# Key pages stored features outermost and gathered as a transposed tile

## The diff under test

The cache is laid out as two arrays before the launch: keys as pages of 128 features by 32 keys, values as pages of 32 keys by 128 numbers. Each page is now two transfers of 16 KB, one that writes 128 partitions by 32 keys into `kraw`, and one that writes 32 partitions by 128 numbers into `vraw`. The four key transposes of a step are dropped, and both parts of the keys are split from `kraw` in SBUF. ScalarE's split waits for the transfers and the scores of the step before; the reload of a buffer waits for the low part of the keys.

```diff
 def load():
     for j, page in enumerate(pages, first):
-        sp.dma_start(kv[PSIZE * (j % PPT):PSIZE * (j % PPT + 1), j // PPT, :],
-                     t["kv"][bass.ds(hk, 1), bass.ds(page, 1)].rearrange("a b t n -> (a b t) n")
-                     ).then_inc(s_kv, 16)
+        sp.dma_start(shared.kraw[p][:, PSIZE * j:PSIZE * (j + 1)],
+                     t["k_pages"][bass.ds(hk, 1), bass.ds(page, 1)].rearrange("a b d n -> (a b d) n")
+                     ).then_inc(shared.s_kv[p], 16)
+        sp.dma_start(shared.vraw[p][PSIZE * (j % PPT):PSIZE * (j % PPT + 1), j // PPT, :],
+                     t["v_pages"][bass.ds(hk, 1), bass.ds(page, 1)].rearrange("a b t n -> (a b t) n")
+                     ).then_inc(shared.s_kv[p], 16)
...
-                    load = load_pages(nc, sp, t, shared, b, hk, kv[p], s_kv[p])
-                    sp.wait_ge(ev["kc_put"], st.past())
+                    load = load_pages(nc, sp, t, shared, b, hk, p)
+                    sp.wait_ge(ev["kc_lo"], st.past())
                     sp.wait_ge(ev["v_out"], st.past())
...
                     if kt >= 2:
                         pe.wait_ge(ev[f"pt_lo_out{kt - 2}"], st.past(-1))
-                    elif st.has(0, STEPS):
-                        pe.wait_ge(ev["kn_lo" if kt else "kc_lo"], st.past())
+                    elif kt and st.has(0, STEPS):
+                        pe.wait_ge(ev["kn_lo"], st.past())
...
-                if st.has(1, STEPS):
-                    pe.wait_ge(s_kv[st.parity(1)], st.loads(1, NPP))
-                    pe.wait_ge(ev["pt_lo_out4"], st.past(-1))
-                    for c in range(CT):
-                        last = nc.tensor.transpose(ring[0][:, c * 128:(c + 1) * 128], kv[i1][:, c, 0:D], ident[:, :])
-                    last.then_inc(ev["kc_put"], 1)
...
-                    act.wait_ge(ev["kc_put"], st.past())
-                    nc.scalar.copy(kt_hi[:, 0:L], ring[0][:, :]).then_inc(ev["kc_hi"], 1)
+                    act.wait_ge(s_kv[st.parity()], st.loads(0, 2 * NPP))
+                    act.wait_ge(ev["s_put3"], st.past(-1))
+                    nc.scalar.copy(kt_hi[:, 0:L], kraw[i0][:, :]).then_inc(ev["kc_hi"], 1)
...
-                    nc.vector.tensor_tensor(kt_lo[:, 0:L], ring[0][:, :], kt_hi[:, 0:L].bitcast(F32), ALU.subtract).then_inc(ev["kc_lo"], 1)
+                    nc.vector.tensor_tensor(kt_lo[:, 0:L], kraw[i0][:, :], kt_hi[:, 0:L].bitcast(F32), ALU.subtract).then_inc(ev["kc_lo"], 1)
...
-    kv = np.concatenate([a["L1_cond_k_cache"], a["L1_cond_v_cache"]], 3).transpose(2, 0, 1, 3)
+    k_pages = a["L1_cond_k_cache"].transpose(2, 0, 3, 1)
+    v_pages = a["L1_cond_v_cache"].transpose(2, 0, 1, 3)
```

More of the change, by code:

```diff
@@ L130 @@
 ATTENTION_EVENTS = {
-    "pe": f"proj q_put kc_put kn_put wo_done {names('s_put', G)} {names('pt_put', KT)} {names('pv', KT)}",
+    "pe": f"proj q_put kn_put wo_done {names('s_put', G)} {names('pt_put', KT)} {names('pv', KT)}",
     "act": f"qkv_out sq_out o_hi_out q_hi kc_hi kn_hi w_hi_out {names('exp', G)} {names('pt_hi_out', KT)}",
@@ L157, in split3, with load_pages @@
     return done
-def load_pages(nc, sp, t, shared, b, hk, kv, s_kv, first=0, n=NPP):
+def load_pages(nc, sp, t, shared, b, hk, p, first=0, n=NPP):
     _, pages = nc.values_load_multi_w_load_instructions(
@@ L326, in body @@
                     u, quarter = divmod(st.value, B // 2) if st.fixed else (1, p)
-                    load_pages(nc, sp, t, shared, u, 0, shared.kv[u], shared.s_kv[u], NPP // 4 * quarter, NPP // 4)()
+                    load_pages(nc, sp, t, shared, u, 0, u, NPP // 4 * quarter, NPP // 4)()
                 if st.fixed and st.value == B - 1:
@@ L627, in attention @@
     ident, attn, w_hi, w_lo = shared.ident, shared.attn, shared.w_hi, shared.w_lo
-    kv, x1t, rope, mask = shared.kv, shared.x1t, shared.rope, shared.mask
+    kraw, vraw, x1t, rope, mask = shared.kraw, shared.vraw, shared.x1t, shared.rope, shared.mask
     s_kv, s_x1t, s_rope, s_mask = shared.s_kv, shared.s_x1t, shared.s_rope, shared.s_mask
@@ L950, in body @@
                 if st.has(1, STEPS):
-                    pool.wait_ge(s_kv[st.parity(1)], st.loads(1, NPP))
+                    pool.wait_ge(s_kv[st.parity(1)], st.loads(1, 2 * NPP))
                     pool.wait_ge(ev["pv4"], st.past(-1))
                     st.hold()
-                    nc.gpsimd.tensor_copy(v_hi[i1][:, 0:CT, :], kv[i1][:, :, D:2 * D])
+                    nc.gpsimd.tensor_copy(v_hi[i1][:, 0:CT, :], vraw[i1][:, :, :])
                     nc.gpsimd.tensor_copy(v_hi[i1][:, CT, :], qkv[:, WP - D:WP]).then_inc(ev["v_hi_out"], 1)
                     pool.wait_ge(ev["v_hi_out"], st.past(1))
-                    nc.gpsimd.tensor_tensor(v_lo[i1][:, 0:CT, :], kv[i1][:, :, D:2 * D],
+                    nc.gpsimd.tensor_tensor(v_lo[i1][:, 0:CT, :], vraw[i1][:, :, :],
                                             v_hi[i1][:, 0:CT, :].bitcast(F32), ALU.subtract)
@@ L1272, in __init__ @@
         self.w_hi, self.w_lo = (sb(n, [128, 2 * WCOLS], F32R) for n in ("w_hi", "w_lo"))
-        self.kv = [sb(f"kv{p}", [128, CT, 2 * D]) for p in two]
+        self.kraw = [sb(f"kraw{p}", [128, L]) for p in two]
+        self.vraw = [sb(f"vraw{p}", [128, CT, D]) for p in two]
         self.x1t = [sb(f"x1ts{p}", [128, 2 * CH * S], F32R) for p in two]
@@ L1361 @@
         "weights": weights,
-        "kv": kv,
+        "k_pages": k_pages,
+        "v_pages": v_pages,
         "scales": row(a["L1_ffn_scales"]),
```

## The computation

```python
q = _rope(_rmsnorm(q, q_norm_w), pos)
k = _rope(_rmsnorm(k, k_norm_w), pos)
kc = k_cache[block_table].reshape(bsz, L, HK, D)
vc = v_cache[block_table].reshape(bsz, L, HK, D)
k_all = jnp.concatenate([kc, k], axis=1)
v_all = jnp.concatenate([vc, v], axis=1)
...
scores = jnp.einsum('bqhd,bkhd->bhqk', q, k_all) * SCALE
scores = jnp.where(valid[:, None, None, :], scores, -1e+30)
probs = jax.nn.softmax(scores, axis=-1)
o = jnp.einsum('bhqk,bkhd->bqhd', probs, v_all)
```

## Baseline

| | |
|---|---|
| median of 3 executions | 1382.06 us (1380.61 to 1387.44) |
| profiled execution, span from the first to the last instruction | 1373.2 us |
| mean granted TensorE clock | 0.983 |
| PE busy, whole span | 1268.1 us (92%) |
| DVE busy, whole span | 1205.4 us (88%) |
| PE / DVE / ACT / POOL busy in the 200 us from 600 to 800 us | 192.71 / 187.07 / 113.86 / 94.58 us |
| DMA in the same stretch | 108 GB/s, engines busy 35% |
| page transfers | 1024, of 32.0 KB |

### One profiled run, no edit

The page is one execution under the profiler, slowest core; times in us unless marked ns, Lnnn a source line. Parts: engine busy times, 40 slices in busy tenths (PEclk is TensorE's granted clock), DMA queues, the critical chain, the costliest instruction groups (busy, mean ns, idle before and its releaser), DMA issues. The chain is left out here.

```text
span 1373.2 us, 31676 instructions
## 1 busy us (share of the span) xinstructions
PE 1268.1 (92%) x7192; PEld 1059.4 (77%) x7192; DVE 1205.4 (88%) x2426; ACT 718.9 (52%) x1378; POOL 629.1 (46%) x643
## 2 busy tenths in 40 slices
PE   5986899999999999999999999999999999999876
PEld 2755788888888888888888888888888888888654
DVE  5656899999999999999999999999999999999656
ACT  3223555555555555655555555555555655555442
POOL 3354454444444544444455444445444444454036
PEclk9997999999999999999999999999999999999999
DMA  6784333333333333333233333332333333332012
GB/s 241 279 296 136 100 108 111 111 110 113 114 97 92 111 110 111 110 115 109 94 99 110 110 110 113 115 97 92 110 111 111 110 115 110 93 98 68 1 31 93
DMA packets 97722, 156.57 MB, mean 114 GB/s; under 512 B 21913, under 2 KB 54810, under 8 KB 96674
## 3 DMA queue, kind: packets, MB, share of 16 engines
q1 hardware_dynamic: 97698, 156.30, 35.6%
HBM read 145.71 MB, written 10.51 MB: 114 GB/s over the span
## 5 line engine op out<-in xcount | busy, mean ns | idle before, releaser
L860 ACT CAST pt_hi<-ring 128x512 fp32r<-128x512 f32 x320 | 186.9, 585 | 315.0 <-PE ring L770 315.0
L899 ACT ACTIVATE prob<-score,nbias,rms 128x640 f32<-128x640 f32 x256 | 236.3, 923 | 86.1 <-DVE nbias L1038 79.7
L974 DVE TENSOR_TENSOR pt_lo<-ring,pt_hi 128x512 fp32r<-128x512 f32 x320 | 217.9, 681 | 14.1 <-ACT pt_hi L860 8.3
L770 PE MATMUL ring<-ident,prob 128*128 128x128 f32 x1280 | 192.9, 274 | 27.4 <-DVE kt_lo L994 27.4
L955 POOL CAST v_hi<-kv 128x512 fp32r<-128x512 f32 x64 | 39.2, 613 | 381.0 <-issue 381.0
L770 PEld LDWEIGHTS ring<-ident,prob 128*128 128x128 f32 x1280 | 154.1, 140 | 73.1 <-issue 35.1
L1034 DVE CUSTOM_DVE_ANT_0 score<-slot,mask 128x640 f32<-128x640 f32 x256 | 207.9, 812 | 0.3 <-PE slot L800 0.3
L990 DVE TENSOR_SCALAR prob<-prob,rsum 128x640 f32<-128x640 f32 x256 | 201.0, 846 | 2.3
L154 PE MATMUL slot<-w_hi,x1ts 128*128 (+1 forms) x512 | 179.1, 350 | 3.0 <-PEq L182 3.0
L156 PE MATMUL slot<-w_hi,x1ts 128*128 (+1 forms) x512 | 173.1, 338 | 0.0
L155 PE MATMUL slot<-w_lo,x1ts 128*128 (+1 forms) x512 | 173.0, 338 | 0.0
(11 more groups left out here) (157 smaller groups left out, 2768.4 us busy)
## 6 DMA issues: line engine op xcount, KB each, us to landing
kv<-in_kv SPq DMA_DIRECT2D x1024, 32.0 KB, 1.6
x1ts<-x1t_scratch SPq DMA_DIRECT2D x64, 512.0 KB, 3.4
mask<-mask_scratch SPq DMA_DIRECT2D x64, 320.0 KB, 3.8
raw<-in_weights SPq DMA_DIRECT2D x63, 320.0 KB, 3.9
rope<-rope_scratch SPq DMA_DIRECT2D x64, 256.0 KB, 3.8
wc<-in_adapter_w SPq DMA_DIRECT2D x8, 1024.0 KB, 5.5
x1t_scratch<-x1t SPq DMA_DIRECT2D x8, 512.0 KB, 4.8
raw_a<-in_weights SPq DMA_DIRECT2D x9, 320.0 KB, 5.9
```

Source lines behind the costliest of these rows:

```text
L770: last = nc.tensor.transpose(bank[:, h * S:(h + 1) * S], prob[i1][:, h, kt * 128:(kt + 1) * 128], ident[:, :])
L860: nc.scalar.copy(pt_hi[u][:, :], ring[kt % 2][:, :]).then_inc(ev[f"pt_hi_out{kt}"], 1)
L899: nc.scalar.activation(prob[i0][:, h, :], score[h % 2][:, :], ACT.Exp, bias=nbias[:, h:h + 1], scale=rms[i0][:, h:h + 1], accum_out=psum_r ...
L974: nc.vector.tensor_tensor(pt_lo[u][:, :], ring[kt % 2][:, :], pt_hi[u][:, :].bitcast(F32), ALU.subtract).then_inc(ev[f"pt_lo_out{kt}"], 1)
```

## A guess before measuring

SyncE's issuing was taken to set the step: 16 more issues, 8.7 us, less 1.2 us of slack, add 7.5 us; times 62 steps that is 465 us, giving 1847 us, range 1700 to 1960 us.

## On the chip

Run time went up by 29.4%.

The changed kernel takes 1788.11 us (median of 4 executions, 1779.37 to 1790.32) against 1382.83 us before (4 executions): a ratio of 1.294, with a 95% interval of 1.290 to 1.297. It is 405.3 us slower.

The account below looks back on a forecast made before the run.

Parts of the forecast that it names:

- SyncE as the hidden bound: SyncE's queue in a step: nearly full, with 1.2 us to spare in 18.4; the 5.67 us before the pages are page-number reads.
- The cost of one more issue: SyncE's page transfers: 16 more issues a step at 0.54 us each, 8.7 us in all.
- Steps times growth: The 62 steps that load pages: each grows by 7.5 us, 465 us in all.
- Narrow rows of the keys: Keys' transfers, 128 rows of 128 bytes a page: could slow the issue to 0.65 us each, giving 1950 us.
- TensorE's saving off the path: Four dropped transposes a step on TensorE: 0.63 us a step, at most 40 us in 64 steps, not shortening the kernel.
- The other side of the prediction: SyncE's 5.67 us before the pages mostly wait for the values' split, extra issues fit: about 1342 us; chance of faster 0.06.

## Review

### Why the prediction was right, and where it was off

The main cause: the kernel became 405 us slower because SyncE, which issues every transfer of an attention step (one key head and one batch) in program order, got 16 more transfers to issue in each of 62 steps. It had about 1.2 us to spare in a step of 18.39 us. The 16 extra issues took 8.0 us, the step became 25.22 us, and from 600 to 800 us no wait of SyncE is listed any more. With the old layout and the transposes kept, and only the page transfers split in two, the kernel took 1763 us: the split alone is 380 of the 405 us.

- **SyncE as the hidden bound: right.** The prediction took the 5.67 us between the end of the mask's issue (the last transfer ahead of the pages) and the first page for instructions, the reading of 16 page numbers, and not for a wait on the split of the values. With one page number read in place of 16 and all transfers kept, that distance, taken from issue to issue, fell from 6.11 to 1.51 us; a wait would have stayed. The kernel fell from 1788 to 1412 us, and its step by 6.2 us: 4.6 us of it in this distance, the rest because the address arithmetic ahead of each page fell away as well.
- **The cost of one more issue: a little too high.** The prediction charged 0.54 us, the 8.6 us of the pages' issues over 16, or 8.7 us a step. (Those 8.6 us hold 15 page intervals and one issue, so the interval was 0.55 us.) One more issue measured 0.50 us, 8.0 us a step. The old interval held address arithmetic that is done once for a page (0.086 us, at the keys' line only) and serves both transfers: the values' issue follows the keys' by 0.44 us, the next page's keys follow after 0.61 us. The issues themselves became longer, 0.34 us for keys and 0.38 us for values against 0.32 us for a whole page before.
- **Steps times growth: the ends were left out.** 62 steps times 6.8 us are 423 us. The kernel grew by 405 us, and the two profiled executions differ by 412 us (spans of 1373.2 and 1785.3 us). In these two, the first input issue of the attention's loop lies 8 us later (120.08 against 112.07 us), the last one 428 us later (1663.45 against 1235.58 us), and what follows the last takes 16 us less (121.9 against 137.6 us of the spans). The prediction put both ends at nothing. The first layer's block also loads its pages with 32 more transfers, and in all four profiles with two transfers a page there the loop starts 8 to 16 us later; whether these transfers are the cause was not tested, nor was why the end is shorter. The prediction gave 1847 us, 59 us above the measured 1788, inside its range of 1700 to 1960: about 42 us of the 59 are the price of the issue (7.5 against 6.83 us a step, times 62), the rest is the ends and the spread between executions.
- **Narrow rows of the keys: small.** It allowed 0.65 us an issue for them, 1950 us in all. The whole of what else the change did, beyond the second issue, is 25 us (1788 against 1763 us with the pages split in two in the old layout). A step was 0.52 us longer than in that kernel, 32 us in 62 steps, near the 0.04 us more for each of 16 pages; the ends took some of it back. The packets rose 2.5 times, and the DMA engines were busy 29.7% of the span against 35.6% before.
- **TensorE's saving off the path: right in this kernel, and smaller than priced.** The prediction held 40 us, 0.63 us a step, out of the sum. With the new key layout but only the keys loaded anew, 16 issues a step, the kernel took 1375 us, 8 us below before and not 40. TensorE's busy time fell by 0.5 us a step, but its waits for VectorE and at the output product rose from 0.69 to 0.91 us, and the step fell by 0.23 us only. The other side of the prediction, 1342 us, was not reached even with SyncE waiting 0.7 us a step.

The Trainium skill (DMA: Bandwidth & Descriptors, "Issuing engines are not separate DMA queues") says that the sequencer's time to start a transfer is usually small relative to the transfer. For a single page that holds here: 0.34 to 0.38 us to issue, and 1.6 to 1.7 us from issue to landing. But the landings overlap and the issues do not: 32 issues with their address work fill 16.8 of 25.2 us a step, while the transfers keep the DMA engines 29.7% busy.

### What to carry to other kernels

The busy shares of the profile leave out what the issuing engine does. Before a change adds transfers, add up that engine's own instructions in one step from the timeline: register reads, checks and address work, and the issues. If the sum is near the step, each further issue lengthens the step by its price less the slack that is left. The bytes mattered little to that price here: a transfer of 16 KB took 0.34 to 0.38 us to issue, one of 512 KB 0.34 us. A layout that saves compute but needs a second transfer for each page should be priced in issues first, and a dynamic page table in register reads: here the 16 reads took 4.6 us more than one, as much as nine further issues.

### What else the runs showed

- One read of a page table by SyncE costs about 0.3 us a number: the load of 16 numbers took 0.97 us and that of one 0.28 us, and each number also needed a register operation (median 0.147 us) and a check (0.018 us) with gaps between them; in all 15 numbers took 4.6 us.
- An issue's length differed between kernels at the same shape. A key page of the same shape took 0.343 us where it followed the values' issue by 0.61 us (the changed kernel), 0.372 us where it followed by 0.48 us (one page number read), and 0.333 us with no values' issue between. The cause was not tested.
- TensorE's granted clock fell although TensorE had less work in a step: from 1.00 of full speed between 600 and 800 us before (2.4 GHz) to a mean of 0.87, and, with the work of before but the pages split in two in the old layout, to 0.84. In the step shown, the projection starts at the lower level (1.2 GHz) after 5.4 us of idling: the granted clock is 0.53 of full speed from 709.24 to 712.65 us and 1.00 from there to 729 us. Lines of the timeline (the value in brackets is the idle time before and its releaser):

```profile
709.24 0.79 PE L154 MATMUL slot<-w_hi,x1ts 128*128 x1 [5.36 <-DMA x1ts<-x1t_scratch]
709.83 0.63 PE L155 MATMUL slot<-w_lo,x1ts 128*128 x1
...
712.65 0.40 PE L156 MATMUL slot<-w_hi,x1ts 128*128 x1
```

From the second on, the first matmuls take 0.63 us, and those from 712.65 us on take 0.40 us, as before the change. This raised TensorE's busy time from 1268 to 1375 us although it had 256 matmuls fewer. The lower clock did not pace the steps from 600 to 800 us: TensorE waited there, and for SyncE no wait is listed.
